# Softmax sums of the second layer: from a VectorE reduction to the exponentials' own accumulator

## The diff under test

In the second layer each of a tile's sixteen exponentials also returns the sum of its 77 results into `den`, and VectorE's reduction over the tile and the wait behind it remain in the first layer only. The semaphore that the reciprocal waits for is still counted by the last of the sixteen.

```diff
                             for h in range(HEADS):
                                 c = slice(h * KEYS, (h + 1) * KEYS)
-                                last = act.activation(prob[:, j, c], prob[:, j, c], ACT.Exp, bias=less_mx[:, j % 2, h:h + 1])
+                                last = act.activation(prob[:, j, c], prob[:, j, c], ACT.Exp, bias=less_mx[:, j % 2, h:h + 1],
+                                                      accum_out=den[:, j % 2, h:h + 1])
                             last.then_inc(S["exp_done"], 1)
...
                         dve.wait_ge(S["exp_done"], n + 1)
-                        dve.tensor_reduce(den[:, i, :], prob[:, j, :].rearrange("p (h k) -> p h k", k=KEYS), X, ALU.add
-                                          ).then_inc(S["den_ready"], 1)
-                        dve.wait_ge(S["den_ready"], n + 1)
+                        if l == 0:
+                            dve.tensor_reduce(den[:, i, :], prob[:, j, :].rearrange("p (h k) -> p h k", k=KEYS), X, ALU.add
+                                              ).then_inc(S["den_ready"], 1)
+                            dve.wait_ge(S["den_ready"], n + 1)
                         if not (isinstance(t, int) and t == 0 and j < 2):
                             dve.wait_ge(S["pn_ready"], n - 1)
                         dve.reciprocal(rden[:, i, :], den[:, i, :]).then_inc(S["rden_ready"], 1)
```

## What the kernel has to compute

```python
x = x + _L0_xattn_ref(_layernorm(x, axis=-1), ctx_1024, ctx_1024, ...)
x = x + _L0_ffn_ref(_layernorm(x, axis=-1), ...)
x = x + _L1_xattn_ref(_layernorm(x, axis=-1), ctx_1024, ctx_1024, mask_1x1xSxS2_ff0, ...)
x = x + _L1_ffn_ref(_layernorm(x, axis=-1), ...)

# in _L1_xattn_ref
scores = jnp.einsum('bhqd,bhkd->bhqk', q, k) / jnp.sqrt(jnp.asarray(HEAD_DIM, q.dtype))
scores = scores + mask
attn = jax.nn.softmax(scores, axis=-1)
out = jnp.einsum('bhqk,bhkd->bhqd', attn, v)
```

## The kernel as it stood

| | |
|---|---|
| time, median of 3 runs | 1701.0 us |
| the profiled execution: its time | 1695.2 us |
| the profiled execution: its span | 1693.4 us |
| TensorE, matmuls | 1416.4 us busy, 84% of the span |
| VectorE | 1136.8 us, 67% |
| ScalarE | 757.2 us, 45% |
| GpSimd | 688.8 us, 41% |
| second layer's attention, 1000 to 1300 us of the span: TensorE, VectorE, ScalarE, GpSimd | 266.7, 231.0, 193.6, 152.0 us busy |

### One profiled run, no edit

The page is one execution under the profiler, slowest core; times in us unless marked ns, Lnnn a source line. Parts: engine busy times, 40 slices in busy tenths (PEclk is TensorE's granted clock), DMA queues, the critical chain, the costliest instruction groups (busy, mean ns, idle before and its releaser), DMA issues. The chain is left out here.

```text
span 1693.4 us, 32385 instructions
## 1 busy us (share of the span) xinstructions
PE 1416.4 (84%) x8880; PEld 1242.2 (73%) x8881; DVE 1136.8 (67%) x2358; ACT 757.2 (45%) x1804; POOL 688.8 (41%) x841
## 2 busy tenths in 40 slices
PE   4359898999997498999993698888889976899896
PEld 2248787888786398989982587778778865788785
DVE  7167788777877664545556677787777675766565
ACT  2134454445434332333332666675676573333332
POOL 4023356446643622222233333563465345333233
PEclk7679999999997699999995799999999987999999
DMA  3511122313223667666761111322223145787786
GB/s 131 218 36 51 47 104 101 107 58 114 102 94 136 247 215 261 214 181 216 220 194 42 29 55 48 108 103 81 76 103 120 59 157 184 257 273 239 223 254 183
DMA packets 102723, 238.77 MB, mean 141 GB/s; under 512 B 19717, under 2 KB 19845, under 8 KB 101416
## 3 DMA queue, kind: packets, MB, share of 16 engines
q1 hardware_dynamic: 75536, 151.72, 29.5%
q0 software_dynamic: 27072, 85.62, 13.2%
HBM read 151.82 MB, written 101.50 MB: 150 GB/s over the span
## 5 line engine op out<-in xcount | busy, mean ns | idle before, releaser
L772 PEld LDWEIGHTS pA<-split 128*128 128x128 f32 x1872 | 244.8, 193 | 58.6 <-issue 49.5
L772 PE MATMUL pA<-split 128*128 x1872 | 256.7, 287 | 33.0 <-DVE split L1458 17.6
L1458 DVE TENSOR_TENSOR split<-pA,split 128x512 fp32r<-128x512 f32 x156 | 107.6, 691 | 162.0 <-ACT split L1032 161.7
L797 PE MATMUL pW<-split 128*128 x702 | 203.9, 417 | 0.2 <-DVE split L1472 0.2
L655 PE MATMUL pW<-split 128*128 128x512 f32 x768 | 198.1, 410 | 2.8 <-DVE split L1191 2.8
L616 PE MATMUL pW<-split 128*128 128x512 f32 x768 | 191.1, 399 | 11.2 <-DVE split L1217 11.2
L1633 POOL TENSOR_TENSOR plain<-plain,rden 128x1232 f32<-128x1232 f32 x64 | 144.2, 2253 | 79.1 <-DVE rden L1171 78.3
L1601 POOL TENSOR_SCALAR veps<-mv 128x1 f32<-128x1 f32 x128 | 28.8, 225 | 359.0 <-DVE mv L1135 309.5
L616 PEld LDWEIGHTS pW<-split 128*128 128x128 f32 x768 | 144.0, 192 | 40.4 <-DVE split L1217 13.0
L655 PEld LDWEIGHTS pW<-split 128*128 128x128 f32 x768 | 146.2, 197 | 32.5 <-DVE split L1191 3.6
L684 PE MATMUL pW<-split 103*128 103x256 f32 (+1 forms) x1152 | 152.9, 294 | 8.1 <-DVE split L1207 8.1
(11 more groups left out here) (163 smaller groups left out, 2564.2 us busy)
## 6 DMA issues: line engine op xcount, KB each, us to landing
plain<-first_slots SPq DMA_DIRECT2D x78, 272.0 KB, 3.6
plain<-half_results SPq DMA_DIRECT2D x78, 264.0 KB, 3.5
plain<-first_slots SPq DMA_DIRECT2D x78, 256.0 KB, 3.5
plain<-second_slots SPq DMA_DIRECT2D x78, 256.0 KB, 3.4
plain<-x SPq DMA_DIRECT2D x64, 256.0 KB, 3.1
plain<-x_after_layer SPq DMA_DIRECT2D x64, 256.0 KB, 2.9
raw_ups<-L_up SPq DMA_DIRECT2D x16, 512.0 KB, 6.0
first_slots<-x SPq DMA_DIRECT2D x1, 4224.0 KB
```

The costliest lines, as they stand in the source:

```text
L772: mm = pe.matmul(bank, xgT[u % 2][a][:, k, :], w_up[b][:, bass.ds(e * (KD * HID) + k * HID, HID)], start=(k == 0 and i == 0), stop=(k == K ...
L797: mm = pe.matmul(pW[2 + u % 2][:, :], hT[u % 2][a][:, k, :], w_dn[:, bass.ds(e * (2 * nk * D) + (b * nk + k) * D, D)], start=(k == 0 and i ...
L1458: dve.tensor_tensor(xgT[u % 2][1], pA[:, u % 2, :].rearrange("p (k n) -> p k n", k=KD), f32(xgT[u % 2][0]), ALU.subtract).then_inc(S["xg_l ...
```

## Expected

It took an alternating VectorE-ScalarE chain per tile as pacing half a stage, ScalarE having almost no slack; eight stages' growth less idle time gave 25 to 51 us, taken as 30 after absorption: 1731 us, between 1704 and 1758.

## Measured

New time over old: 1.0179, so slower.

The kernel after takes 1728.4 us (median of 4 runs, 1726.0 to 1735.8) against 1700.1 us before (median of 4). The ratio is 1.0179, with a 95% interval of 1.0131 to 1.0227: slower by 1.8%. The profiled execution has a span of 1728.2 us, 34.8 us over that of before, which was a faster execution than its median (1695.2 us). Of the 34.8 us, 28.4 us lie between the first and the last of the second layer's exponentials, and 6.4 us ahead of and behind them, where the two kernels are the same.

A forecast was written before the change was run, and what follows sets the result against it.

The forecast's parts named there:

- VectorE's saving: Second layer's attention: dropping VectorE's 1.41 us reduction per tile starts ScalarE sooner only by its idle 0.63 and 0.81 us.
- The price of a sum: ScalarE's exponentials, second layer: returning 512 sums, which no row prices, adds 1.5 to 2.6 us per tile of sixteen.
- the lower bound: ScalarE's exponentials: returning a sum only ends their overlap (350 ns alone, 257 ns each in sixteen), about 93 x 16 = 1.5 us a tile.
- The upper bound: ScalarE's exponentials: a returned sum costs as much as ScalarE's smallest copy, 165 ns, so 2.6 us a tile.
- Which tiles pay: Second layer's stages: tile 0's exponentials have room behind them; those of tiles 1, 2 and 3 do not.
- The sum per stage: Tiles 1 to 3, growth less idle time: 3 x 1.5 - 1.44 = 3.1 us to 3 x 2.6 - 1.44 = 6.4 us.
- Eight equal stages: Second layer's attention: the loss per stage counted over eight stages, 25 to 51 us.
- Absorption in waits for scattered rows: Some of the 25 to 51 us is absorbed in waits for scattered rows, so 30 us was taken.

## Review

### Why the prediction was right or wrong

**The direction held and the number came close; the main cause is the accumulator reads on ScalarE.** The prediction gave 1731 us, between 1704 and 1758; the kernel takes 1728.4 us. Returning a sum costs an instruction of its own behind each exponential, 512 in all. With these reads added and VectorE's reduction kept, the kernel took 1730.7 us, 1.0187 times the time of before (1.0163 to 1.021), as slow as the change. ScalarE's 45% share of the span before hid that it was the pacing link in the first half of a stage (four tiles of 128 tokens) of the second layer's attention, with 0.6 to 0.8 us of idle time before a tile's exponentials.

**VectorE's saving: the step held in size.** The prediction said that the 1.41 us a tile that VectorE no longer works can start ScalarE sooner only by ScalarE's idle time, 1.44 us a stage. With neither reads nor reduction the kernel took 1694.8 us, ratio 0.9961 (0.9943 to 0.9979): some 6 us from 32 x 1.41 = 45 us of VectorE work. The middle stages gained 1.62 us each and the opening ones nothing. Where ScalarE's block of exponentials is longer, the saving has no measurable worth: with the reads and the reduction the ratio is 1.0187, with the reads and no reduction 1.0179.

**The price of a sum: the lower bound was right in size by luck, its mechanism was not.** The prediction's bounds were 93 ns a sum, if only the overlap of neighbouring exponentials ends, and 165 ns, if it costs as much as ScalarE's smallest copy. It took the overlap from 4.11 us divided by 16; the starts are 251 ns apart, and by them the overlap is 99 ns. In the trace of the kernel after the overlap does not end. A read of about 195 ns stands between two exponentials and overlaps with both, and moves them from 251 to 343 ns apart: 92 ns a sum, 1.48 us a tile. The upper bound took the length of an instruction for the distance that it adds; the read is longer than the copy and yet adds only half its length.

**Which tiles pay: the step held.** The prediction put the loss on tiles 1, 2 and 3 and gave tile 0 room. With the change on tile 0 alone the kernel took 1697.6 us, ratio 0.9975 (0.9963 to 0.9986); on tile 3 alone 1717.8 us, ratio 1.0103 (1.0085 to 1.0121). The number of reads is the same in both. In a middle stage of the kernel after, tile 1's exponentials start 10.41 us behind tile 0's, and 10.39 us before. Tiles 1 and 2 were not tried by themselves.

**The sum per stage: close, but it left out a term.** At 1.5 us a tile it came to 3.1 us, and the middle five stages grew by 3.19 us each. ScalarE's own path, from tile 1's exponentials to the copies of the transposed probabilities, grew by 2.9 us on average in the seven stages behind the opening one. What comes on top was not traced row by row; TensorE's clock, for which the prediction had no term, is a likely part of it. With the change on tile 3 alone a stage grew by 2.27 us where ScalarE's block grew by 1.48 us: behind a wait of 1.82 us for ScalarE the granted clock was 0.50, and twelve transposes took 2.86 us in every stage, against 1.96 us on average before. In the kernel after, the same transposes took 1.98 to 2.86 us, 2.55 on average; how much of its loss the clock makes was not measured by itself.

**Eight equal stages: the step failed.** The prediction multiplied the loss of one stage by eight. Room behind tile 0 exists only where the previous stage's residuals and norms run alongside. In the opening stage they are missing, tile 1's exponentials start 9.64 us behind tile 0's where it was 8.16 us, and ScalarE's path up to the first copies of transposed probabilities grew by 4.5 us. With 2.9 us in each of the other seven stages that makes 24.8 us, close to the prediction's 8 x 3.1 = 25 us, while the stretch from the second layer's first exponential to its last grew by 28.4 us. The 3.6 us between the two were not traced.

**Absorption in waits for scattered rows: not borne out.** The prediction expected some of the loss to vanish there. VectorE's wait for these transfers ahead of the residual was 6.8 us between 1000 and 1300 us before and 10.1 us after, so this wait did not shrink in that stretch. The 30 us were chosen between sums of 25 and 51 us, with an absorption that no row sized and with no term for the clock; that the measured 28.3 us lie so near is in part luck.

### What to carry to other kernels

A sum that an engine returns "with" its operation can be an instruction of its own: count how many there are (here one for each head, not one for each tile) and on which queue, and price it by the distance that it adds between neighbours, not by its length. An operation moved off a busy engine was worth no more here than about the idle time of the engine that waits for it; read that time in the rows just ahead of the waiting instruction, not in the shares of the span. Where a stage has a tile with room behind it, the same change can be a small gain on that one and a loss on another.

### What the runs showed of the hardware that was not expected

The accumulator read (185 to 222 ns each over 512 of them) costs 92 ns of ScalarE's time, since it overlaps with the exponential ahead of it and with the one behind. The exponential itself hardly gets longer by accumulating: 355 ns against 350 ns.

A longer wait of TensorE cost more than itself. With the sums of tile 3 alone returned by ScalarE, TensorE idled 1.82 to 2.29 us for ScalarE's copy once in each of six stages; each time the granted clock fell to 0.50, and the twelve transposes behind it took 2.86 us, where at 1.00 they take 1.53. In the kernel before it idled 0.36 to 0.63 us at that place, and the clock fell in three of the six stages and stayed at 1.00 in the other three. So shorter idling did not keep the clock up reliably, and what separates those stages was not found.
